# Moving one shared tile's second product ahead of the last batch's transposes, its neighbour's first product between transposes and gate logits, and one rstd two sends earlier

## Chip, cores and metric

The kernel runs on one core of one Trainium2 chip. The metric is the device time of one execution in microseconds; the median of several executions is given, with the lowest and the highest. Apart from these, one execution was recorded by the hardware profiler: its span runs from the first to the last recorded instruction, and its own device time is a little longer than its span. Times like "at 301.17" are microseconds from the span's start.

## What is computed

The reference is one transformer layer over B = 8 batches of S = 1024 tokens, D = 128 wide: a modulated layer norm, an attention whose weights are `exp(tanh(score * 1/distance))`, a gated residual, a second modulated layer norm, and a mixture of 8 experts with top 2 routing beside one shared expert:

```python
h = _layernorm(x) * (1 + ca) + sa
x = x + ga * attention(h, W, b)
h = _layernorm(x) * (1 + cb) + sb
logits = h @ Wg
top_vals, top_idx = top_k(logits, 2);  top_w = softmax(top_vals)
sparse = sum over the two experts e of top_w * (relu(h @ W1[e] + b1[e]) @ W2[e] + b2[e])
shared = relu(h @ Ws1 + bs1) @ Ws2 + bs2
out = x + gb * (sparse + shared)
```

## The kernel before, in words

The program is written out by hand for each engine; each engine runs its own list in order, and semaphores join them. The order in the source is the order on the engine. There are three stages.

1. **Attention**, batch by batch (b = 0 to 7). TensorE makes scores and values, VectorE scales and normalises, ScalarE does tanh and exp, GpSimd sends rows. While batch b is in attention, batch b-1 is put through its second layer norm and gate logits, and batch b-2 through the rest of its routing: the ranks within each expert, the row numbers ("slots"), and the sends.
2. **The front of the shared expert**, tiles 0 to 7 of 512 tokens (of 16), while the last batch (b = 7) finishes its norm, gate and routing. Everything around the change lies here. A tile n has an **up product** `shared_up(n)` (first matrix, 12 matmuls of 512 columns on TensorE, lines 1746 to 1748), a ReLU `relu(n, ...)` on ScalarE (line 968), and a **down product** `shared_down(n)` (second matrix, 32 matmuls of 128 columns, line 1954), whose result ScalarE copies out with `evacuate_shared(n)` (line 987). Before an up product its input is split in two parts: ScalarE makes the high part (line 958) and VectorE the low part (line 1285), both in functions called `split_x(n, ...)`. An up product also waits for the ReLU of the tile before it, since both use the same PSUM.
3. **The experts**: 47 tiles of 512 or 256 rows, taken from a table in device memory (`rows_x`) where each token's row has been sent to its expert's region, then the shared expert's tiles 8 to 15 and the sum.

The last batch's routing is one chain over four engines in stage 2. VectorE makes means and variances (`moments_2(7)`, line 1079). GpSimd makes 1/sqrt of the variance (`rstd_2(7)`, lines 555 and 557). VectorE normalises (`normalise_2(7)`, line 1169) into `rows_all`. TensorE transposes that (`transpose_h2(7, 0)` and `(7, 1)`, line 1729), ScalarE copies the two halves out with scale and shift (`stage_h2t`, line 849), and TensorE makes the gate logits (`gate_logits(7)`, line 1787). VectorE picks the two experts (`choose`, from line 1219) and counts them (`count_chosen`, to line 1242). TensorE makes the ranks (`ranks(7)`, lines 1793 and 1794), VectorE takes them (`take_ranks`, line 1252) and writes the slots (`assign`, to line 1277, after which `slots_ready` is raised). Then VectorE makes the table of tiles (`total_counts`, `large_tiles`, `small_tiles`, `small_table`, lines 1489 to 1483), for which TensorE adds up the counts (`total_ranks`, line 1968). `last_rows()` on VectorE (lines 1431 to 1433) makes the rows that are sent.

The rows go out as indirect DMAs of 128 rows each, issued by GpSimd (`send_next()`, line 577). After the attention 36 are left: 4 of batch 5, 16 of batch 6 and 16 of batch 7. The first of a batch waits for that batch's `slots_ready`. Three waits on `hidden_ready` (a count that each ReLU raises twice) stand between them; before the 16th, the 26th and the 30th: at 5, 9 and 12, that is after the first half of `relu(2)`, the first half of `relu(4)` and the second half of `relu(5)`. The sync engine (SP) loads the rows of the first three expert tiles (line 409) only when every send has landed. TensorE's first use of them is `transpose_rows(0, 0)` (line 2005), which stands after `shared_down(6)` and ahead of `shared_down(7)`.

Of the kernel before, what the change touches and what calls it, by code (L numbers as in the profile page):

```python
# [35 lines left out]
B, S, D = 8, 1024, 128  # L36
# [74 lines left out]
def adaln_moe(nc, x, c_t, wmod, w_att, b_att, wg, packs, out):  # L111
    with ExitStack() as ctx:
# [30 lines left out]
        w_shared = sb("w_shared", [P, PACK])  # L143
# [345 lines left out]
        def _(pool):  # L489
# [229 lines left out]
            def send_next():  # L719
                b, m = next(order)  # L720
                if m == 0:
                    pool.wait_ge(slots_ready, b + 1)
                if m == G:
                    pool.wait_ge(*((last_second, 1) if b == B - 1 else (second_rows, b + 1)))
                scatter(b, m)

            send_next()
            send_next()
            send_next()
            send_next()  # L730
            send_next()
            send_next()
            send_next()
            send_next()
            send_next()
            rstd_2(B - 1)
            send_next()
            send_next()
            send_next()
            send_next()  # L740
            send_next()
            send_next()
            pool.wait_ge(hidden_ready, 5)
            send_next()
            send_next()
            send_next()
            send_next()
            send_next()
            send_next()
            send_next()  # L750
            send_next()
            send_next()
            send_next()
            pool.wait_ge(hidden_ready, 9)
            send_next()
            send_next()
            send_next()
            send_next()
            pool.wait_ge(hidden_ready, 12)
            send_next()  # L760
            send_next()
            send_next()
            send_next()
            send_next()
            send_next()
            send_next()


            def send(i, pos, paced=True):

# [29 lines left out]
        def _(act):  # L800
# [46 lines left out]
            def stage_h2t(b, half, bank=misc[:, :]):  # L847
                act.wait_ge(h2t_ps_ready, 2 * b + half + 1)
                nc.scalar.activation(h2_t[:, b * S + half * 512:b * S + half * 512 + 512], bank, ACT.Identity,
                                     scale=mod_col[:, 3, b:b + 1], bias=mod_col[:, 1, b:b + 1]).then_inc(h2t_staged, 1)  # L850

            def gap_exponent(b):
                act.wait_ge(gap_ready, b + 1)
                nc.scalar.activation(gap_e[:, :], gap[:, :], ACT.Exp).then_inc(gap_exp, 1)
# [99 lines left out]
            def split_x(n, par, src):  # L954

                wait(act, up_ready, HALVES * (n - 1))
                rows = src.shape[-1]
                nc.scalar.activation(xt_hi[par][:, 0:rows], src, ACT.Copy).then_inc(x_hi_ready, 1)
# [5 lines left out]
            def relu(n, w, par, rows=TILE):  # L964
                for c in range(C):
                    if c % PART == 0:
                        act.wait_ge(up_ready, HALVES * n + c // PART + 1)
                    ins = nc.scalar.activation(hidden[par][:, c, 0:rows], score[:, c, 0:rows], ACT.Relu,  # L968
                                               bias=w[:, B1_AT + c:B1_AT + c + 1])
                    if c % PART == PART - 1:  # L970
                        ins.then_inc(hidden_ready, 1)

            def shared_rows(n):
                return h2_t[:, n * TILE:(n + 1) * TILE]
# [9 lines left out]
            def evacuate_shared(n):  # L984

                act.wait_ge(down_ready, n + 1)
                nc.scalar.activation(shared_rows(n), yacc[n % 2], ACT.Copy).then_inc(y_evac, 1)
# [3 lines left out]
            split_x(2, 0, shared_rows(2))  # L991
            relu(1, w_shared, 1)
            evacuate_shared(0)
            stage_h2t(B - 1, 0)
            stage_h2t(B - 1, 1, xt_ps[0])
            split_x(3, 1, shared_rows(3))
            split_x(4, 0, shared_rows(4))
            relu(2, w_shared, 0)
            gap_exponent(B - 1)
            evacuate_shared(1)  # L1000
            relu(3, w_shared, 1)
            split_x(5, 1, shared_rows(5))
            evacuate_shared(2)
            split_x(6, 0, shared_rows(6))
            relu(4, w_shared, 0)
            evacuate_shared(3)
            relu(5, w_shared, 1)
            split_x(7, 1, shared_rows(7))
# [61 lines left out]
        def _(dve):  # L1070
# [92 lines left out]
            def normalise_2(b, to=xhat2):  # L1163
                dve.wait_ge(ln2_rstd, b + 1)
                if to is xhat2:
                    wait(dve, ln2_h, b)
                    wait(dve, h2t_ps_ready, 2 * b)
                for g in range(G):
                    ins = nc.vector.tensor_scalar(to[:, g, :], res[:, bass.ds(b * G + g, 1), :].rearrange("p o d -> p (o d)"),  # L1169
                                                  moments2[:, g, 0:1], rstd2[:, g:g + 1], ALU.subtract, ALU.mult)  # L1170
                ins.then_inc(ln2_xhat, 1)
# [109 lines left out]
            def split_x(n, par, src):  # L1281

                dve.wait_ge(x_hi_ready, n + 1)
                rows = src.shape[-1]
                nc.vector.tensor_tensor(xt_lo[par][:, 0:rows], src, xt_hi[par][:, 0:rows].bitcast(F32), ALU.subtract).then_inc(x_split, 1)  # L1285
# [118 lines left out]
            def shared_rows(n):  # L1404
                return h2_t[:, n * TILE:(n + 1) * TILE]
# [115 lines left out]
            split_x(2, 0, shared_rows(2))  # L1521
            moments_2(B - 1)
            normalise_2(B - 1, last_xhat)
            last_rows()
            route_chain[B - 1] = choose(B - 1)
            count_chosen(B - 1, route_chain[B - 1])
            take_ranks(B - 1)
            split_x(3, 1, shared_rows(3))
            assign(B - 1)
            split_x(4, 0, shared_rows(4))  # L1530
            total_counts()
            large_tiles()
            split_x(5, 1, shared_rows(5))
            small_tiles()
            small_table()
            split_x(6, 0, shared_rows(6))
# [181 lines left out]
        def _(pe):  # L1718
# [59 lines left out]
            def transpose_h2(b, half, bank=misc, rows=xhat2):  # L1778
                pe.wait_ge(ln2_xhat, b + 1)
                if half and bank is misc:  # L1780
                    pe.wait_ge(h2t_staged, 2 * b + 1)
                misc_rows(rows, half, bank).then_inc(h2t_ps_ready, 1)
# [177 lines left out]
            def shared_up(n):  # L1960
                up(n, 0, n % 2, 0, first=(n == 0))
# [16 lines left out]
            shared_down(0)  # L1978
            shared_up(1)
            shared_up(2)  # L1980
            pe.wait_ge(rank_used, B - 1)
            transpose_h2(B - 1, 0, misc, last_xhat)
            transpose_h2(B - 1, 1, xt_ps[0], last_xhat)
            gate_logits(B - 1)
            shared_down(1)
            ranks(B - 1)
            shared_down(2)
            shared_up(3)
            total_ranks()
            shared_up(4)  # L1990
            shared_down(3)
            shared_up(5)
            shared_down(4)
# [97 lines left out]
```

## Time and profile before

| what | before |
|---|---|
| median of 3 executions | 650.17 us (649.95 to 651.16) |
| the profiled execution, own time | 649.77 us |
| its span | 648.0 us |
| TensorE (PE) busy | 611.2 us, 94% of the span |
| VectorE (DVE) busy | 460.6 us, 71% |
| ScalarE (ACT) busy | 401.9 us, 62% |
| GpSimd (POOL) busy | 344.2 us, 53% |
| granted TensorE clock, mean over the span | 0.987 of full |

How to read it: the profiled execution's own time is 1.77 us more than its span, for what lies around the recorded instructions. Busy times overlap, since the engines work side by side; an engine at 94% leaves little for the others to be waited for. The granted clock has two levels here, 1.00 and 0.50 of full; a figure between them is a mean over a stretch that holds both. In the rows, PE stands for TensorE's matmuls, DVE for VectorE, ACT for ScalarE, POOL for GpSimd and SPq for the sync engine's DMA queue. Starts of matmuls are recorded, and their ends modelled: a run of matmuls is best measured from its start to the start of what follows.

### The profile page before, as it was taken

The numbers are of one execution on the slowest core, as the hardware profiler recorded it, in microseconds if no ns is written. First come the engines' busy times: TensorE is split into PE (matmuls) and PEld (weight loads), VectorE is DVE, ScalarE is ACT, GpSimd is POOL, SyncE is SP. The second block draws the span as 40 slices with busy tenths as digits, with TensorE's granted clock in tenths as the row PEclk, the third lists the DMA queues.
The fourth block names the chain that finished last, engine by engine and source line by source line (L and its number), as shares of the span: only waits on it lengthen the run. The fifth ranks groups of instructions, "written<-read, shape, count | busy, mean of one in ns | idle before, by whom it ended". The sixth has DMA issues, their size and how long they took to land.

```text
span 648.0 us, 13360 instructions
## 1 busy us (share of the span) xinstructions
PE 611.2 (94%) x4311; PEld 557.7 (86%) x4311; DVE 460.6 (71%) x1403; ACT 401.9 (62%) x643; POOL 344.2 (53%) x341
## 2 busy tenths in 40 slices
PE   3898999999999998986999999999999999999995
PEld 2586988898889897885999999999999999999995
DVE  7889888898989898984632666776545545453788
ACT  3588787878787876554356555565655656555441
POOL 4541614766666666767560566666655556556000
PEclk9999999999999999987999999999999999999999
DMA  7140000111111110111166466556666666611982
GB/s 291 43 163 2 1 1 10 38 33 34 35 34 34 34 39 33 42 43 46 59 206 201 149 176 204 185 177 198 187 214 187 185 196 191 201 33 35 360 306 114
DMA packets 29885, 76.44 MB, mean 118 GB/s; under 512 B 7126, under 2 KB 11374, under 8 KB 29712
## 3 DMA queue, kind: packets, MB, share of 16 engines
q1 hardware_dynamic: 20480, 58.49, 27.8%
q0 software_dynamic: 8640, 16.93, 7.7%
q8 instruction: 23, 0.38, 0.3%
q10 hardware_dynamic: 720, 0.47, 0.2%
q14 instruction: 22, 0.18, 0.1%
HBM read 53.53 MB, written 23.24 MB: 118 GB/s over the span
## 4 chain that ended last, share of the span: by engine, by line
PE 49%; DVE 3%; issue 1%; ACT 0%; ACTq 0%
PE value L1954 24%; PE score L1746 7%; PE score L1748 7%; PE score L1747 7%; PE value L2005 2%; PE misc L1954 1%; PE misc L2005 1%; PE misc L1787 1%; PE value L2044 1%; DVE res L1659 0%; DVE rows_all L1169 0%; ACT work L968 0%; DVE rows_all L1657 0%; DVE rows_all L1658 0%; DVE rows_all L1655 0%
## 5 line engine op out<-in xcount | busy, mean ns | idle before, releaser
L781 POOL DMA_INDIRECT rows_z<-tile_y,tags x138 | 143.1, 1037 | 110.1 <-DVE tile_y L1571 48.6
L1746 PE MATMUL score<-h_hi,h_lo 128*128 128x512 f32 (+1 forms) x252 | 93.8, 372 | 2.1 <-DVE h_hi L1285 1.8
L1774 PE MATMUL value<-w_ring,work 128*128 128x129 f32 x768 | 93.5, 279 | 2.0 <-ACT work L841 1.9
L1774 PEld LDWEIGHTS value<-w_ring,work 128*128 128x128 f32 x768 | 91.1, 195 | 4.3 <-ACT work L841 2.5
L968 ACT ACTIVATE work<-score,w_ring 128x512 f32<-128x512 f32 (+1 forms) x96 | 53.1, 615 | 58.8 <-PE score L1748 57.2
L1748 PE MATMUL score<-h_hi,h_lo 128*128 128x512 f32 (+1 forms) x252 | 88.6, 352 | 0.0
L1747 PE MATMUL score<-h_hi,h_lo 128*128 128x512 f32 (+1 forms) x252 | 88.3, 350 | 0.0
L577 POOL DMA_INDIRECT rows_x<-work,slot x64 | 64.8, 1012 | 39.8 <-issue 15.2
L839 ACT ACTIVATE work<-work 128x1024 f32<-128x1024 f32 x64 | 67.2, 1050 | 26.6 <-DVE work L1182 26.4
L1182 DVE TENSOR_TENSOR work<-score,lw 128x1024 f32<-128x1024 f32 x64 | 76.5, 1214 | 1.8 <-PE score L1748 1.2
L1954 PE MATMUL value<-w_ring,work 128*128 128x128 f32 x640 | 75.4, 275 | 0.0
L1954 PEld LDWEIGHTS value<-w_ring,work 128*128 128x128 f32 x640 | 73.3, 192 | 0.0
L841 ACT ACTIVATE work<-work 128x1024 f32<-128x1024 f32 x64 | 67.8, 1059 | 2.0
L968 ACT ACTIVATE work<-score,rows_all 128x256 f32<-128x256 f32 (+1 forms) x92 | 43.8, 547 | 38.6 <-PE score L1748 37.8
L968 ACT ACTIVATE work<-score,w_shared 128x512 f32<-128x512 f32 x64 | 40.3, 684 | 41.0 <-PE score L1748 39.6
L1746 PE MATMUL score<-q_hi,h_lo 128*128 128x512 f32 x128 | 53.8, 420 | 4.8 <-DVE work L1182 4.3
L1289 DVE TENSOR_TENSOR h_lo<-w_ring,h_lo 128x512 fp32r<-128x512 f32 x24 | 16.6, 693 | 55.8 <-ACT h_lo L961 55.7
L1954 PE MATMUL value<-rows_all,work 128*128 128x128 f32 x464 | 55.4, 275 | 0.0
L1746 PEld LDWEIGHTS score<-h_hi,h_lo 128*128 128x128 f32 x252 | 47.6, 189 | 7.9 <-DVE rows_all L1191 1.9
L1954 PEld LDWEIGHTS value<-rows_all,work 128*128 128x128 f32 x464 | 53.6, 192 | 0.1
L1748 PEld LDWEIGHTS score<-h_hi,h_lo 128*128 128x128 f32 x252 | 47.4, 188 | 6.6
L1747 PEld LDWEIGHTS score<-h_hi,h_lo 128*128 128x128 f32 x252 | 47.7, 189 | 4.9
(253 smaller groups left out, 1218.2 us busy)
## 6 DMA issues: line engine op xcount, KB each, us to landing
w_ring<-packs SPq DMA_DIRECT2D x24, 578.0 KB, 3.8
rows_all<-packs SPq DMA_DIRECT2D x23, 578.0 KB, 3.9
lw<-rows_x SPq DMA_DIRECT2D x24, 260.0 KB, 3.5
res<-x SPq DMA_DIRECT2D x8, 512.0 KB, 6.0
h_t<-rows_z SPq DMA_DIRECT2D x3, 1024.0 KB, 9.7
mod<-mod_rows SPq DMA_DIRECT2D x1, 2560.0 KB, 10.0
rows_z<-tile_y,tags POOLq DMA_INDIRECT x142
rows_all<-rows_z SPq DMA_DIRECT2D x2, 1024.0 KB, 12.4
```

The source lines that it names most:

```text
L577: nc.gpsimd.indirect_dma_start(rows_x[:, :], bass.IndirectOffsetOnAxis(ap=slot[b % 2][:, k, g:g + 1], axis=0), (rows_1, rows_2)[k][b % 2][ ...
L781: nc.gpsimd.indirect_dma_start(rows_z[:, :], bass.IndirectOffsetOnAxis(ap=tags[pos][:, k, 0:1].bitcast(I32), axis=0), tile_y[par][:, k, :] ...
L839: nc.scalar.activation(prob[:, t % 4, :], prob[:, t % 4, :], ACT.Tanh).then_inc(tanh_done, 1)
L841: nc.scalar.activation(prob[:, t % 4, :], prob[:, t % 4, :], ACT.Exp).then_inc(exp_done, 1)
L968: ins = nc.scalar.activation(hidden[par][:, c, 0:rows], score[:, c, 0:rows], ACT.Relu, bias=w[:, B1_AT + c:B1_AT + c + 1])
L1182: nc.vector.tensor_tensor(prob[:, t % 4, :].rearrange("p (h n) -> p h n", h=2), score[:, 2 * (t % 2):2 * (t % 2) + 2, :], lw[:, at:at + S] ...
L1746: nc.tensor.matmul(out, a_lo, b_hi, start=True, stop=False)
L1747: nc.tensor.matmul(out, a_hi, b_lo, start=False, stop=False)
L1748: return nc.tensor.matmul(out, a_hi, b_hi, start=False, stop=True)
L1774: ins = nc.tensor.matmul(value[:, s // 3, c0:c0 + D + 1], prob[:, t % 4, s * P:(s + 1) * P], normal[b % 3][:, t, :], start=(t == 0 and s % ...
L1954: ins = nc.tensor.matmul(bank[:, k * D:(k + 1) * D], hidden[part][:, c, k * P:(k + 1) * P], w[:, W2_AT + c * D:W2_AT + (c + 1) * D], start ...
L2005: ins = nc.tensor.transpose(xt_ps[pos % 2][:, k * P:(k + 1) * P], tile_x[pos][:, k, 0:D], ident[:, :])
```

## The change

Only the order of work in stage 2 changes; no instruction is added or taken out (on ScalarE two splits that ran as a pair now stand apart). On TensorE `shared_down(1)` goes ahead of the last batch's transposes, `shared_up(3)` goes between the transposes and the gate logits, `shared_down(2)` goes ahead of the ranks, and `shared_up(4)` ahead of `total_ranks`. ScalarE and VectorE take their splits, ReLUs and copies in the order that this asks for. GpSimd issues 7 sends ahead of `rstd_2(7)` in place of 9, and 8 in place of 6 behind it. The new `for` loops write the same calls shorter.

```diff
@@ gpsimd @@
-            send_next()
...
+            for _ in range(7):
+                send_next()
             rstd_2(B - 1)
...
+            for _ in range(8):
+                send_next()
             pool.wait_ge(hidden_ready, 5)
...
@@ scalar @@
             evacuate_shared(0)
+            split_x(3, 1, shared_rows(3))
+            relu(2, w_shared, 0)
+            split_x(4, 0, shared_rows(4))
+            evacuate_shared(1)
             stage_h2t(B - 1, 0)
             stage_h2t(B - 1, 1, xt_ps[0])
-            split_x(3, 1, shared_rows(3))
-            split_x(4, 0, shared_rows(4))
-            relu(2, w_shared, 0)
-            gap_exponent(B - 1)
-            evacuate_shared(1)
             relu(3, w_shared, 1)
             split_x(5, 1, shared_rows(5))
+            gap_exponent(B - 1)
             evacuate_shared(2)
+            relu(4, w_shared, 0)
             split_x(6, 0, shared_rows(6))
-            relu(4, w_shared, 0)
             evacuate_shared(3)
@@ vector @@
             normalise_2(B - 1, last_xhat)
+            split_x(3, 1, shared_rows(3))
             last_rows()
+            split_x(4, 0, shared_rows(4))
             route_chain[B - 1] = choose(B - 1)
             count_chosen(B - 1, route_chain[B - 1])
             take_ranks(B - 1)
-            split_x(3, 1, shared_rows(3))
             assign(B - 1)
-            split_x(4, 0, shared_rows(4))
+            split_x(5, 1, shared_rows(5))
             total_counts()
             large_tiles()
-            split_x(5, 1, shared_rows(5))
             small_tiles()
@@ tensor @@
             shared_up(2)
+            shared_down(1)
             pe.wait_ge(rank_used, B - 1)
             transpose_h2(B - 1, 0, misc, last_xhat)
             transpose_h2(B - 1, 1, xt_ps[0], last_xhat)
+            shared_up(3)
             gate_logits(B - 1)
-            shared_down(1)
+            shared_down(2)
             ranks(B - 1)
-            shared_down(2)
-            shared_up(3)
+            shared_up(4)
             total_ranks()
-            shared_up(4)
             shared_down(3)
```

TensorE, from the end of `shared_up(2)` to the ranks, before. The names are the result and, behind the arrow, the two operands: `misc` and `value` from `ident,rows_all` are the transposes, `wg_sb` is the gate matrix, `value<-w_shared,work` is a down product, `misc<-prefix,before` the ranks. In brackets stand the semaphores waited for:

```order
L1748 MATMUL score<-h_hi,h_lo 128x512
L1729 MATMUL misc<-ident,rows_all 128x128 [waits ln2_xhat,rank_used]
L1729 MATMUL misc<-ident,rows_all 128x128 x3
L1729 MATMUL value<-ident,rows_all 128x128 [waits ln2_xhat]
L1729 MATMUL value<-ident,rows_all 128x128 x3
L1787 MATMUL misc<-wg_sb,h_t 128x8 [waits h2t_staged]
L1787 MATMUL misc<-wg_sb,h_t 128x8 x7
L1954 MATMUL value<-w_shared,work 128x128 [waits hidden_ready]
L1954 MATMUL value<-w_shared,work 128x128 x7
```

The same place in the change (its lines are numbered 27 lower), to the first matmuls of `shared_up(3)`:

```order
L1721 MATMUL score<-h_hi,h_lo 128x512
L1927 MATMUL value<-w_shared,work 128x128 [waits hidden_ready]
L1927 MATMUL value<-w_shared,work 128x128 x7
L1927 MATMUL value<-w_shared,work 128x128 [waits hidden_ready]
L1927 MATMUL value<-w_shared,work 128x128 x7
L1702 MATMUL misc<-ident,rows_all 128x128 [waits ln2_xhat,rank_used]
L1702 MATMUL misc<-ident,rows_all 128x128 x3
L1702 MATMUL value<-ident,rows_all 128x128 [waits ln2_xhat]
L1702 MATMUL value<-ident,rows_all 128x128 x3
L1719 MATMUL score<-h_hi,h_lo 128x512 [waits hidden_ready,x_split,w_split]
```

What moved: the whole down product of tile 1 now stands in front of the first transpose, and the transposes are followed by an up product and no longer by the gate logits.

GpSimd, around `rstd_2(7)`, before (`rows_x<-row,slot` is one send of batch 6's first copies):

```order
L577 DMA rows_x<-row,slot 67840x130 [waits slots_ready]
L577 DMA rows_x<-row,slot 67840x130 x4
L555 TENSOR_SCALAR rstd<-moments 128x8 [waits ln2_moments]
L557 TENSOR_TENSOR rstd<-rstd,minus_half 128x8 [waits ln2_pool_step]
L577 DMA rows_x<-row,slot 67840x130 x3
```

And in the change:

```order
L577 DMA rows_x<-row,slot 67840x130 [waits slots_ready]
L577 DMA rows_x<-row,slot 67840x130 x2
L555 TENSOR_SCALAR rstd<-moments 128x8 [waits ln2_moments]
L557 TENSOR_TENSOR rstd<-rstd,minus_half 128x8 [waits ln2_pool_step]
L577 DMA rows_x<-row,slot 67840x130 x5
```

Two sends have moved from in front of the rstd to behind it; their number is the same.

## Rows read from the trace of the kernel before

**Rows 1.** The page's part 2: clock granted in 40 equal slices, in tenths.
```profile
PEclk9999999999999999987999999999999999999999
```
**Rows 2.** TensorE in order of time: start, duration, line, result and operands, [idle before].
```profile
296.65 0.39 PE L1748 MATMUL score<-h_hi,h_lo 128*128 128x512 f32 x1
301.17 1.09 PE L1729 MATMUL misc<-ident,rows_all 128*128 128x128 f32 x4 [4.14 <-DVE rows_all L1169]
...
312.62 0.29 PE L1793 MATMUL misc<-prefix,before 128*128 128x8 f32 x2
...
312.98 3.82 PE L1954 MATMUL value<-w_shared,work 128*128 128x128 f32 x32
316.56 0.47 PE L1746 MATMUL score<-h_hi,h_lo 128*128 128x512 f32 x1
...
319.39 0.28 PE L1968 MATMUL misc<-carry,ones 128*128 128x8 f32 x2
...
345.03 0.60 PE L2005 MATMUL value<-ident,lw 128*128 128x128 f32 x4
```
**Rows 3.** Stretches: length, then busy time by engine (PE first), granted clock, DMA.
```profile
276.60:279.90 3.30, 3.22 (x15) 3.25 (x16) 3.13 (x31) 3.27 (x4) 2.48 (x3) 0.50 0.13 42
300.50:310.60 10.10, 8.56 (x39) 8.19 (x40) 6.97 (x36) 5.11 (x9) 7.68 (x8) 0.50 0.17 55
```
**Rows 4.** TensorE in order of time, batch 6's transposes and gate logits.
```profile
273.08 0.60 PE L1729 MATMUL misc<-ident,rows_all 128*128 128x128 f32 x4
274.55 1.95 PE L1787 MATMUL misc<-wg_sb,h_t 128*128 128x8 f32 x16 [0.87 <-ACT h_t L849]
```
**Rows 5.** ScalarE in order of time: `relu(1)`.
```profile
292.66 2.65 ACT L968 ACTIVATE work<-score,w_shared 128x512 f32<-128x512 f32 x4 [3.64 <-PE score L1748]
```
**Rows 6.** VectorE in order of time: norm, choice and tables of the last batch.
```profile
293.08 0.64 DVE L1079 BATCH_NORM_AGGREGATE moments<-stats 128x2 f32<-128x6 f32 x8
298.86 2.17 DVE L1169 TENSOR_SCALAR rows_all<-res,moments,rstd 128x128 f32<-128x128 f32 x8 [5.13 <-POOL rstd L557]
303.21 1.23 DVE L1431 TENSOR_TENSOR rows_all<-rows_all,mod 128x1024 f32<-128x1024 f32 x1 [2.18 <-issue]
...
307.61 0.22 DVE L1219 COPY logits<-misc 128x64 f32<-128x64 f32 x1 [0.78 <-PE misc L1787]
...
310.65 0.75 DVE L1242 TENSOR_TENSOR prefix<-prefix 128x64 f32<-128x64 f32 x3
313.17 0.22 DVE L1252 TENSOR_TENSOR place<-prefix,misc 128x64 f32<-128x64 f32 x1 [1.77 <-PE misc L1794]
...
316.13 0.17 DVE L1277 TENSOR_SCALAR token_no<-token_no 128x8 f32<-128x8 f32 x1
...
319.71 0.17 DVE L1489 TENSOR_TENSOR count<-misc,region_at 128x8 f32<-128x8 f32 x1 [2.68 <-PE misc L1968]
...
329.24 0.68 DVE L1285 TENSOR_TENSOR h_hi<-h_t,h_hi 128x512 fp32r<-128x512 f32 x1
```
**Rows 7.** GpSimd in order of time: the rstd, and sends of batches 6 and 7.
```profile
296.81 0.25 POOL L555 TENSOR_SCALAR rstd<-moments 128x8 f32<-128x8 f32 x1
...
311.88 0.96 POOL L577 DMA_INDIRECT rows_x<-rows_all,slot  x1 [0.30 <-issue]
316.58 1.28 POOL L577 DMA_INDIRECT rows_x<-work,slot  x1 [3.74 <-DVE token_no L1277]
...
324.74 0.96 POOL L577 DMA_INDIRECT rows_x<-work,slot  x1 [1.82 <-ACT work L968]
...
330.57 0.96 POOL L577 DMA_INDIRECT rows_x<-work,slot  x1 [0.98 <-ACT work L968]
...
338.14 0.96 POOL L577 DMA_INDIRECT rows_x<-work,slot  x1 [0.30 <-issue]
```
**Rows 8.** SP's queue: the loads of the first three expert tiles' rows.
```profile
340.82 1.37 SPq L409 DMA_DIRECT2D lw<-rows_x  x3
```
**Rows 9.** The same line: time to landing, for the first load alone.
```profile
DMA to landing us min/median/max: 2.8/2.8/2.8
```

More of the change, by code:

```diff
@@ L725, in send_next @@
                 scatter(b, m)
-            send_next()
[L728 to L735, printed above, removed]
-            rstd_2(B - 1)
[L737 to L742, printed above, removed]
-            pool.wait_ge(hidden_ready, 5)
[L744 to L753, printed above, removed]
+            for _ in range(7):
+                send_next()
+            rstd_2(B - 1)
+            for _ in range(8):
+                send_next()
+            pool.wait_ge(hidden_ready, 5)
+            for _ in range(10):
+                send_next()
             pool.wait_ge(hidden_ready, 9)
[L755 to L758, printed above, removed]
+            for _ in range(4):
+                send_next()
             pool.wait_ge(hidden_ready, 12)
[L760 to L766, printed above, removed]
+            for _ in range(7):
+                send_next()
             def send(i, pos, paced=True):
```

## Prediction

> **What bounds the kernel now.** I read the page first: TensorE is busy 94% of the span, and its clock sits at the full level but for two slices, the 18th and 19th [rows 1]. So TensorE's own list is the kernel's length, and what there is to win is where it waits or runs slowly. The timeline of TensorE over those slices shows the one long wait: `shared_up(2)` issues its last matmul at 296.65, and the next thing in the list, the last batch's transposes, starts at 301.17, after 4.14 us idle for VectorE's normalised rows [rows 2]. The stretches then show the second loss: from 300.5 to 310.6 the granted clock is 0.50, the 1.2 GHz level, while TensorE is busy for 8.56 of those 10.10 us [rows 3]. It fell after the idle stretch and rose during the down product that followed. From 312.98 on TensorE has no wait worth the name up to 345.03, where it transposes the first expert rows [rows 2]. VectorE's timeline names the cause of the wait: it has the moments at 293.72 but normalises only from 298.86, 5.13 us idle for GpSimd's rstd, and GpSimd starts that rstd at 296.81, because two more sends stood in front of it [rows 6, 7].
>
> Second comes the chain that could take over: slots of batch 7, 16 sends, the load of the first rows. The slots are ready at 316.30, the sends run from 316.58 to 338.14, SP loads the first rows at 340.82, they land 2.8 us later at 343.6 [rows 6 to 9]. TensorE wants them at 345.03. This chain has only 1.4 us of slack, so whatever TensorE gains beyond that counts only if the sends come forward too.
>
> **The change, part by part.** The sum goes against the profiled execution (649.77 us, 0.40 below the median of 650.17).
>
> *The rstd two sends earlier.* The last seven sends of batch 7 start at 330.57 to 338.14, six gaps, so 1.26 us each [rows 7]. Two fewer in front: the rstd starts at 296.81 - 2.52 = 294.3, just after the moments (293.72), so it does not wait. VectorE follows 2.05 us behind (296.81 to 298.86) and takes 2.17 [rows 6, 7]: the rows are ready at 298.5, not 301.0. The two sends go out after it. GpSimd's work up to its 20th send is the same and ends at 312.84 as before, and nobody waits for a single send of batch 6.
>
> *`shared_down(1)` first.* It needs `relu(1)`, ended at 295.31 [rows 5]. It starts at about 296.9 and takes what the next down product takes at the full level, 312.98 to 316.56 = 3.58 [rows 2]: to 300.5. The rows are then two microseconds old, so the 4.14 us wait is filled, and there is no idle stretch for the clock to fall after. What would follow it is late by nothing: the transposes start at 300.5 in place of 301.17.
>
> *Transposes, `shared_up(3)`, logits.* Four transposes are recorded at 0.60 us at the full level, with overlap [rows 4]; for eight I take 1.0 us (bounds 0.9 and 1.2): 301.5. The up product takes 316.56 to 319.39 = 2.83 [rows 2]: 304.3. It needs its input's low part, now made directly behind the normalising (0.68 us, as the split at 329.24 [rows 6]), at 299.2; and `relu(2)`, which ScalarE now does before it stages the transposes. That ReLU takes 2.65 like the first [rows 5] from about 297, so is done before 300, then one short split and one copy of about 0.6 each; the staging is not delayed. The staging of the halves now lies under the up product, where before TensorE waited 0.87 for it in batch 6 [rows 4]. Logits take 1.95 [rows 4]: to 306.3. VectorE has meanwhile done its three 1.23 us row operations and a split, begun when the transposes end: 301.5 + 3.7 + 0.7 = 305.9, just free. Its choice starts at 306.3, against 307.61 before. So the logits come earlier although 2.8 us of other work went in front of them.
>
> *Route chain.* 307.61 to 311.40 was 3.8 us [rows 6]: chosen at 310.1. `shared_down(2)` fills TensorE from 306.3 to 309.9, so the ranks wait some 0.2 us and start at 310.1; before they started at 312.62, behind the slow down product, 1.2 us after VectorE was ready. Ranks to `take_ranks` 0.55, and from there to the slots 3.13 less the split (about 0.6) that no longer stands between: 310.1 + 0.55 + 2.5 = 313.2 [rows 2, 6]. That is 3.1 earlier than 316.30, and GpSimd is free at 312.84 to use it [rows 7].
>
> *Sends.* From 316.58 to 338.14 are 21.56 us, in which GpSimd idles 1.82 and 0.98 for two ReLUs, 2.2 us beyond the usual 0.30 gaps [rows 7]. ScalarE and TensorE are ahead now, so both waits go (left in, they would cost 2.2). First send at 313.5, last at 313.5 + 19.4 = 332.9. SP loads 2.68 later, 335.5; the rows land 2.8 later, 338.3; TensorE starts at about 338.4 [rows 7 to 9].
>
> *TensorE to that place.* From 312.98 to 345.03 it did 32.05 us, of which one down and one up product now lie before the ranks: 32.05 - 3.58 - 2.83 = 25.64 [rows 2]. Ranks end at 310.5, so it arrives at 336.1, and **waits about 2.3 us for the rows**. The one tight point inside is `shared_up(6)`, which needs the split behind all tables. They took 319.71 to 329.24, less the split of tile 5 now ahead of them, 8.9 us [rows 6]; from 313.8 that gives 322.7, split done 323.4, and TensorE is there at 323.45. Up to 2.3 us late would still cost nothing.
>
> *Sum.* TensorE passes the first expert transposes at 338.4, not 345.03: **6.6 us gained** out of 8.9 on TensorE alone, since 2.3 are handed back at the new wait. Behind that place the work and its order are the same and its loads come forward by 5.3 us; TensorE is the bound there before and after, so nothing more is given back. 649.77 - 6.6 = 643.2; against the median, **643.6**. Bounds of the unknown parts: the wait for first rows can be 0.6 longer (a later landing) or 0.6 shorter, the eight transposes and the split at the tight point move it by 0.3: 642.7 to 644.6.
>
> **A rule against the row.** The clock stayed at full through short waits and fell after the 4.14 us one, but it also fell at about 276.5, after transposes, a 0.87 us wait and 1.95 us of logits [rows 3, 4], where TensorE had hardly been idle. The Trainium skill ("TensorE: Matmul & The Clock Gate", Part 1) says that the throttled state is the default and activity releases it. This case's trace agrees as far as it shows a fall after thin work. By that rule the new 2.3 us wait is itself a place where the clock may fall; the first rival prices this from rows.
>
> **Rivals.**
> 1. *The clock falls at the new wait.* The speaking row is the fall at 276.5; against it, the wait is shorter than 4.14 and dense work stands on both sides. A low stretch of 3.3 us [rows 3] costs half of it, 1.7: 645.2, chance 0.15. One as long as 10.1 us costs 5.1: 648.7, chance 0.04.
> 2. *The clock falls at the logits all the same*, as in batch 6. `shared_down(2)` at the low level then costs 1.6 more, the ranks and all sends come 1.5 later: 645.1, chance 0.08. Against it: there are no waits beside these logits now.
> 3. *No gain arrives.* The sends or the expert loads, not TensorE, set the pace after all, or the order on ScalarE makes TensorE wait where it did not: about 650, chance 0.06. Against it: GpSimd and SP are idle for long stretches around there, and each input worked out above is early.
> 4. *Slower.* The low level sets in at the new wait and holds into the expert tiles. It pays back the 6.6 us once it lasts more than 13.2 us; at twice the longest stretch seen, 20.2 us, it costs 10.1: 653.7, chance 0.03. The expert tiles are dense, which is where the level rose before.
>
> **Numbers.** The forecast itself has 0.64. A measurement of this kernel tells about 0.2%, 1.3 us, from no change. Faster by more: 0.64 + 0.15 + 0.04 + 0.08 = 0.91; same 0.06; slower 0.03. The range takes in the bounds and rivals 1 (short) and 2 with the same spread: 642.3 to 646.6.
>
> **What the profile after would show.** Transposes at about 300.5 with no wait ahead; clock 1.00 from 280 to 336; logits ending at 306.3; first send of batch 7 at 313.5 and last at 332.9 without a wait on ScalarE; SP's row loads at 335.5; a wait of about 2.3 us for DMA ahead of the first expert transposes. A slow stretch of the clock between 300 and 311, a send of batch 7 waiting for a ReLU, or a TensorE wait above 0.5 us before 336 would prove the step wrong to which it belongs.

## The result, and the profile after

| what | before | changed |
|---|---|---|
| median | 649.9 us (648.79 to 651.41, 12 runs) | 647.38 us (645.75 to 649.61, 12 runs) |
| ratio to before | | 0.9966 (95% interval 0.9954 to 0.9978) |
| the profiled execution, own time | 649.77 us | 649.44 us |
| its span | 648.0 us | 647.7 us |
| granted TensorE clock, mean | 0.987 | 0.982 |

The change makes the kernel 0.34% faster, 2.5 us by the medians. The forecast was 6.6 us (643.6, range 642.3 to 646.6), so the direction was right, and the size was wrong and outside the range. One later execution of the changed kernel took 1576.46 us and is left out everywhere below.

The profiled execution after is one of the slowest of its 12, so it has to be read in pieces. TensorE in order of time (start, duration, line, result and operands, [idle before]), from batch 6's logits to the second expert transposes; these answer to [rows 2, 4]:

```profile
274.40 2.43 PE L1760 MATMUL misc<-wg_sb,h_t 128*128 128x8 f32 x16 [0.87 <-ACT h_t L822]
...
299.24 3.74 PE L1927 MATMUL value<-w_shared,work 128*128 128x128 f32 x32
302.81 0.60 PE L1702 MATMUL misc<-ident,rows_all 128*128 128x128 f32 x4
303.24 0.60 PE L1702 MATMUL value<-ident,rows_all 128*128 128x128 f32 x4
...
306.42 1.85 PE L1760 MATMUL misc<-wg_sb,h_t 128*128 128x8 f32 x16
308.13 3.82 PE L1927 MATMUL value<-w_shared,work 128*128 128x128 f32 x32
312.15 0.39 PE L1766 MATMUL misc<-prefix,before 128*128 128x8 f32 x2 [0.20 <-DVE prefix L1215]
...
342.21 1.08 PE L1978 MATMUL value<-ident,lw 128*128 128x128 f32 x4 [3.66 <-DMA lw<-rows_x]
343.10 5.78 PE L1927 MATMUL value<-w_shared,work 128*128 128x128 f32 x32
348.71 0.38 PE L1978 MATMUL misc<-ident,lw 128*128 128x128 f32 x2
```

The reader sees the old wait of 4.14 us gone: `shared_down(1)` fills it and the transposes start behind it with no idle time. The wait has moved: 3.66 us for the first expert rows. The down product behind it takes from 343.10 to 348.71, 5.61 us, where the same product took 3.58 at the full level [rows 2].

The stretches of that execution (length, then busy time of PE, PEld, DVE, ACT and POOL, granted clock, DMA share, GB/s), which answer to [rows 3]:

```profile
275.90:282.60 6.70, 6.70 (x33) 6.70 (x33) 4.18 (x34) 5.09 (x8) 4.73 (x5) 0.51 0.18 55
286.00:289.30 3.30, 3.30 (x9) 2.60 (x8) 3.30 (x13) 1.26 (x2) 1.40 (x2) 0.50 0.12 40
298.90:302.80 3.90, 3.90 (x35) 3.82 (x34) 1.24 (x4) 2.60 (x5) 2.89 (x4) 1.00 0.15 51
302.80:340.40 37.60, 35.55 (x252) 32.62 (x250) 20.32 (x96) 19.87 (x33) 26.35 (x25) 1.00 0.38 124
340.60:347.20 6.60, 4.99 (x24) 5.02 (x25) 0.77 (x2) 0.60 (x1) 0.00 (x0) 0.50 0.89 281
```

The low stretch from 300.5 to 310.6 is gone, as forecast. One has come behind the new wait, 340.6 to 347.2. The two at 276 and 286 lie ahead of the first instruction that the change moves. They made everything behind them 2.3 us late in this execution (`shared_down(1)` at 299.24, not 296.9), and other executions of the same kernel do not have them (below).

GpSimd in order of time; these answer to [rows 7]:

```profile
295.31 0.27 POOL L555 TENSOR_SCALAR rstd<-moments 128x8 f32<-128x8 f32 x1
...
304.04 1.96 POOL L577 DMA_INDIRECT rows_x<-rows_all,slot  x1 [0.30 <-issue]
306.30 0.96 POOL L577 DMA_INDIRECT rows_x<-rows_all,slot  x1 [0.30 <-issue]
307.57 1.43 POOL L577 DMA_INDIRECT rows_x<-rows_all,slot  x1 [0.30 <-issue]
...
315.62 1.24 POOL L577 DMA_INDIRECT rows_x<-work,slot  x1 [0.30 <-DVE token_no L1250]
318.45 1.13 POOL L577 DMA_INDIRECT rows_x<-work,slot  x1 [1.58 <-issue]
...
324.93 1.45 POOL L577 DMA_INDIRECT rows_x<-work,slot  x1 [0.30 <-issue]
...
336.78 0.96 POOL L577 DMA_INDIRECT rows_x<-work,slot  x1 [0.30 <-issue]
```

The idle times before a send were 3.74, 1.82 and 0.98 us; none of these waits is left, so GpSimd waits for no other engine from batch 6's first send to batch 7's last. It still ends only 1.4 us earlier than before (338.14). Some sends last up to 1.96 us, not 0.96, and one idle time of 1.58 stands behind batch 7's first send. VectorE in order of time shows what ran when the long ones started:

```profile
303.94 1.23 DVE L1404 TENSOR_TENSOR rows_all<-rows_all,mod 128x1024 f32<-128x1024 f32 x1 [3.80 <-issue]
...
307.48 0.68 DVE L1258 TENSOR_TENSOR h_hi<-h_t,h_hi 128x512 fp32r<-128x512 f32 x1
...
324.87 1.28 DVE L1258 TENSOR_TENSOR h_hi<-h_t,h_hi 128x512 fp32r<-128x512 f32 x2
```

Each long send (304.04, 307.57, 324.93) starts just after a VectorE operation on two operands has started (303.94, 307.48, 324.87), and ends about one normal send after that operation does: 303.94 + 1.23 = 305.17, and 304.04 + 1.96 - 0.96 = 305.04.

### The profile page after: what moved, and what is told of

Its sections match the earlier page's. It is cut to its first block, busy times and chain, and to the rows that moved or that the text cites. A ratio compares the mean times of both kernels' runs of the same rounds, so it can differ in the third digit from the quotient of the medians.

```text
span 647.7 us, 13359 instructions
## 1 busy us (share of the span) xinstructions
PE 612.9 (95%) x4311; PEld 560.6 (87%) x4311; DVE 459.3 (71%) x1403; ACT 402.1 (62%) x643; POOL 344.9 (53%) x341
## 4 chain that ended last, share of the span: by engine, by line
PE 72%; DVE 15%; ACT 5%; issue 4%; POOL 3%; DMA 1%; DVEq 0%; ACTq 0%; POOLq 0%; SPq 0%
PE value L1927 23%; PE value L1747 12%; PE score L1719 10%; PE score L1721 9%; PE score L1720 9%; PE misc L1760 2%; DVE rows_all L1177 2%; PE value L1978 2%; DVE rows_all L1164 2%; POOL rows_x L577 1%; ACT work L814 1%; DVE work L1155 1%; DVE stats L1048 1%; ACT work L812 1%; PE misc L1702 1%
## 5 line engine op out<-in xcount | busy, mean ns | idle before, releaser
L1721 PEld LDWEIGHTS score<-h_hi,h_lo 128*128 128x128 f32 x252 | 47.7, 189 | 6.7
```

What stands on the lines that cost most here:

```text
L1721: return nc.tensor.matmul(out, a_hi, b_hi, start=False, stop=True)
```

## Experiments

All times of a job are from one chip, and each kernel's ratio is to the kernel before on that chip. The medians of the kernel before in the three jobs are 650.09, 649.73 and 650.04 us. A difference below 1 us between two variants is within what these intervals allow, and where two variants ran in different jobs the ratios are the safer thing to compare.

### Is the changed kernel's slow profile the rule?

> The changed kernel unaltered, for a second profile. Theory A (the new wait costs): TensorE again waits 3 to 4 us for the first expert rows and the clock is at 0.50 behind that wait for some 3 to 7 us; the median stays near 647.4. Theory B (chance: the low stretches ahead of the change, 275.9 to 282.7 and 286 to 289.4 in the first profile, made that execution and the median slow): those stretches lie elsewhere or are gone, the wait is about 2.3 us, and executions without them are near 643.5.

Measured: 647.38 us (five executions), ratio 0.9948 (0.9933 to 0.9963). In the second profile TensorE waited again:

```profile
342.81 0.99 PE L1978 MATMUL value<-ident,lw 128*128 128x128 f32 x4 [4.19 <-DMA lw<-rows_x]
348.48 0.38 PE L1978 MATMUL misc<-ident,lw 128*128 128x128 f32 x2
```

The clock was low behind the wait, for 3.4 us, and the early low stretches lay elsewhere (25.5 to 32.5 and 278 to 281.5). So the wait belongs to the changed kernel, and the stretches ahead of the change are chance. They widen the spread of both kernels, but explain no shortfall: no execution of 17 came below 645.2.

### Does the low clock behind the new wait cost the gain?

`keep_busy` and `keep_busy_half` put unneeded matmuls into the wait. They change no result of the kernel:

```diff
+            for _ in range(24):          # keep_busy_half: 12
+                nc.tensor.matmul(misc[:, 0:P], ident[:, :], ident[:, :], start=True, stop=True)
             transpose_rows(0, 0, True)
```

> The changed kernel with 24 unneeded matmuls of 128 columns (about 2.6 us at the full level) between shared_down(6) and the first expert transposes, so inside the new wait. Theory A: they delay nothing, since the rows come later still, and the clock stays at 1.00 through the transposes and shared_down(7); about 2.0 us less than the changed kernel, so near 645.3. Theory B: the clock was not the cost; no difference from 647.4, or up to 1 us more if the wait is shorter than 2.6 us.

> The changed kernel with 12 unneeded matmuls (2.7 us at the full level) inside the new wait; the 24 of the run before took 5.4 us and outlasted it. If the low clock behind the wait costs: TensorE still waits some 1 us for the rows, the transposes and shared_down(7) run at 1.00, the time is 1 to 2 us under the changed kernel's 647.4. If the cost is the late rows alone: no difference from 647.4.

Measured: 646.45 us, ratio 0.9947 (0.9933 to 0.9962), and 646.74 us, ratio 0.9959 (0.9944 to 0.9974). 24 matmuls took 5.4 us and filled the whole wait (each is recorded as two, as those of the down products are): the first transposes followed them without idle time, 2.76 us after SP had issued the load, and in the profiles with a wait that distance is 2.7 to 3.0. With 12, TensorE still waited, at the full level afterwards:

```profile
342.00 0.66 PE L1978 MATMUL value<-ident,lw 128*128 128x128 f32 x4 [2.53 <-DMA lw<-rows_x]
346.07 0.38 PE L1978 MATMUL misc<-ident,lw 128*128 128x128 f32 x2
```

First to second expert transposes take 4.07 us here, against 6.50 and 5.67 in the two profiles above. But much of that is taken back by the landing: from the last send to the second transposes it is 10.4 us here, 11.9 and 11.0 there. SP issued the load of the first rows 3.6 and 3.5 us behind the last send in these two profiles, where it was 2.5 in both profiles of the changed kernel; why is open. The medians move by 0.6 to 0.9, inside the intervals, so they do not show a cost of the low level. Single profiles do: `keep_busy` and `dve_one` (below) start the first expert transposes at 341.02 and 340.91 and the second at 345.03 and 346.58, and the two executions took 645.76 and 647.25 us. So a low stretch of 3.4 us costs about 1.5 us there, not the 4 that are missing.

### Which part of the change does the work?

`rstd_alone` is the kernel before with nothing but the rstd moved (7 sends ahead of it). `order_alone` is the changed kernel with the rstd back behind 9.

> The kernel before with only the rstd behind 7 sends in place of 9. Transposes 2.5 us earlier, the wait ahead of them 1.6 in place of 4.1 us. Theory A: slots of batch 7 come 2.5 us earlier, or more if the clock stays up (then down(1) is at full level too), but GpSimd is free only at 312.8 and the sends still wait for two ReLUs; TensorE gains 2.5 to 6.5 and hands back part at the first rows: 2 to 4 us less than before, 646 to 648, so about as good as the whole change. Theory B: 2.5 to 6.5 us less than before with nothing handed back.

> The changed order of TensorE, ScalarE and VectorE, but the rstd behind 9 sends as before. Theory S (GpSimd's chain of 32 sends and one rstd from batch 6's slots to the last send sets the rows, and it starts and lasts the same): the transposes wait 0.5 us, and the rows come when they came in the changed kernel; 647.4 within 1 us. Theory T (TensorE's own list sets the gain): the transposes are 0.5 us later, so 0.5 slower than the changed kernel; the two differ in whether TensorE's wait for the first rows shrinks by that 0.5.

Measured: `rstd_alone` 646.61 us (646.33 to 646.71), ratio 0.9947 (0.9934 to 0.9959); `order_alone` 646.36 us, ratio 0.9946 (0.993 to 0.9963). **Either part alone gives as much as both.** Their TensorE rows, of `rstd_alone`:

```profile
298.56 0.63 PE L1729 MATMUL misc<-ident,rows_all 128*128 128x128 f32 x4 [1.59 <-DVE rows_all L1169]
...
300.72 3.58 PE L1787 MATMUL misc<-wg_sb,h_t 128*128 128x8 f32 x16 [1.10 <-ACT h_t L849]
...
341.59 0.60 PE L2005 MATMUL value<-ident,lw 128*128 128x128 f32 x4
345.60 0.38 PE L2005 MATMUL misc<-ident,lw 128*128 128x128 f32 x2
```

SP's load of the first rows in `rstd_alone`:

```profile
337.20 1.37 SPq L409 DMA_DIRECT2D lw<-rows_x  x3
```

and TensorE's of `order_alone`:

```profile
300.92 0.63 PE L1702 MATMUL misc<-ident,rows_all 128*128 128x128 f32 x4 [0.53 <-DVE rows_all L1142]
...
340.44 0.66 PE L1978 MATMUL value<-ident,lw 128*128 128x128 f32 x4 [3.74 <-DMA lw<-rows_x]
346.11 0.38 PE L1978 MATMUL misc<-ident,lw 128*128 128x128 f32 x2
```

In `rstd_alone` TensorE is slower (it waits 1.59, the clock is low from about 300 to 307, the logits take 3.58) and reaches the first expert rows at 341.59 with no wait. In `order_alone` it is there 4.9 us earlier, at 336.7, and stands still for 3.74. The last send went out at 334.70 and 334.97, and SP issued the load of the first rows at 337.20 and 337.47. In `order_alone` the rows end TensorE's wait at 340.44, 2.97 later; by the same distance they were there at about 340.2 in `rstd_alone` (an estimate), and TensorE came 1.4 us after them. So no earliness of TensorE can bring the first transposes below about 340 in either kernel, which leaves `order_alone` 1.15 us ahead at that place, and the low level behind its wait takes that back: the second transposes start at 345.60 and 346.11.

### Is it GpSimd's chain?

`pool_late` adds one pow on GpSimd behind the 20th send, so just ahead of batch 7's first; `assign_first` lets VectorE write batch 6's slots ahead of `add_attended(7)`:

```diff
# pool_late
+            nc.gpsimd.tensor_tensor(scratch[:, 0:G], ones[:, 0:G], minus_half[:, 0:G], ALU.pow).then_inc(scratch_done, 1)
+            pool.wait_ge(scratch_done, 1)
# assign_first
-            add_attended(B - 1)
             assign(B - 2)
+            add_attended(B - 1)
```

> The changed kernel with one more pow of 8 columns on GpSimd (about 1.9 us with its wait) behind the 20th send. Theory S: the last send, the first rows and the end come 1.9 us later, 649.3. Theory T: GpSimd has slack, no difference.

> The changed kernel with VectorE's assign(6) ahead of add_attended(7), so that batch 6's slots, and with them GpSimd's chain of sends, start 1.2 us earlier. Theory S: the last send and the rows come up to 1.2 us earlier, 646.2, and TensorE waits less. Theory T: no gain, or a loss of up to 0.3 as the moments are not earlier.

Measured: `pool_late` 648.12 us, ratio 0.9979 (0.9968 to 0.999), 0.7 over the changed kernel. `assign_first` 645.24 us, ratio 0.9946 (0.9926 to 0.9966), 2.1 under it by the medians. Both go the way of the send chain, and their ratios lie clear of each other; but neither is shown to differ from the changed kernel, whose ratios of 0.9966 and 0.9948 have intervals that overlap one or both of theirs. The gain of `assign_first` is also not the sends' alone: in its profile the first transposes start 0.75 us earlier than in that of `dve_one` (340.16 against 340.91), and the clock stayed full behind a wait of 3.59 us, which makes another 1.6. `pool_late` loses less than its 1.9. Its GpSimd rows show why:

```profile
313.67 1.68 POOL L737 TENSOR_TENSOR scratch<-ones,minus_half 128x8 f32<-128x8 f32 x1
315.64 1.03 POOL L579 DMA_INDIRECT rows_x<-work,slot  x1 [0.29 <-POOL scratch L737]
317.21 0.96 POOL L579 DMA_INDIRECT rows_x<-work,slot  x1 [0.54 <-issue]
```

The first of batch 7's sends is the one at 315.64. Behind it stands an idle time of 1.6 to 2.0 us in every other profile of the changed order, and here it is 0.54, so most of the added work was paid for by a shorter pause. The pause is also missing in the kernel before, where GpSimd had just waited 3.74 us for the slots. It stands at the same place in `rstd_alone` (1.68) and `rstd_assign` (1.74), so it seems to come wherever sends ran with no wait above 0.6 us up to there. What GpSimd waits for stays open; the profile names only "issue".

### What makes sends long?

`dve_two` adds 8 two-operand additions on VectorE behind the last shared split, when it would be idle and sends are still going out; `dve_one` adds 8 copies at the same place (`tensor_copy` with `res[:, 0:6, :]` as its only operand, all else alike). The edit of `dve_two`:

```diff
             split_x(7, 1, shared_rows(7))
+            for i in range(8):
+                nc.vector.tensor_tensor(scratch[:, :].rearrange("p (g d) -> p g d", g=6), res[:, 0:6, :], res[:, 6:12, :], ALU.add).then_inc(scratch_done, 1)
+                dve.wait_ge(scratch_done, i + 1)
```

> The changed kernel with 8 unneeded additions of two operands (128x768) on VectorE behind the last shared split, while GpSimd issues the last sends of batch 7 and VectorE would be idle. Theory P (a send issued while VectorE runs a two-operand operation is held until that ends): sends of 0.96 us become up to 1.7 us, the last send comes 2 to 5 us later and with it the first rows and the end. Theory N (the long sends have another cause, such as the DMA queue): all these sends stay at 0.96 with steps of 1.26.

> The same with 8 copies (one operand, 128x768) in place of the additions. Theory P, if it is the second operand that collides: the sends stay at 0.96. If any VectorE operation collides, they lengthen as in the run with additions. Theory N: 0.96 in both.

One execution each: 650.5 us and 647.25 us. VectorE and GpSimd in order of time, of `dve_two`:

```profile
324.10 7.90 DVE L1514 TENSOR_TENSOR scratch<-res 128x768 f32<-128x768 f32 x8
```
```profile
325.32 1.56 POOL L579 DMA_INDIRECT rows_x<-work,slot  x1 [0.30 <-issue]
327.18 1.68 POOL L579 DMA_INDIRECT rows_x<-work,slot  x1 [0.31 <-issue]
329.16 1.68 POOL L579 DMA_INDIRECT rows_x<-work,slot  x1 [0.30 <-issue]
331.15 1.69 POOL L579 DMA_INDIRECT rows_x<-work,slot  x1 [0.30 <-issue]
333.14 0.96 POOL L579 DMA_INDIRECT rows_x<-work,slot  x1 [0.30 <-issue]
```

and of `dve_one`:

```profile
324.14 5.06 DVE L1514 COPY scratch<-res 128x768 f32<-128x768 f32 x8
```
```profile
325.36 0.96 POOL L579 DMA_INDIRECT rows_x<-work,slot  x1 [0.30 <-issue]
326.62 0.96 POOL L579 DMA_INDIRECT rows_x<-work,slot  x1 [0.30 <-issue]
327.88 0.96 POOL L579 DMA_INDIRECT rows_x<-work,slot  x1 [0.30 <-issue]
```

While the additions run, each send takes 1.56 to 1.69 us, and the first one after them takes 0.96 again. Under the copies they take 0.96. The last send moves from 335.47 to 338.19, and the wait for the first rows from 4.30 to 7.12 us. Theory P is shown for these additions: four sends in a row are long under them, the next is not, and copies at the same place leave them alone. It does not hold for every operation on two operands: in the kernel before, a send at 285.19 took 0.96 us beside the eight `SCALAR_TENSOR_TENSOR` of 128 columns that ran from 284.41 to 286.60.

### Versions that put the pieces together

`down_around` does the first half of `shared_down(7)` ahead of the first expert transposes and the second half behind them. `assign_down` is that with `assign_first`. `rstd_assign` is `rstd_alone` with `assign_first`.

> The changed kernel with the first half of shared_down(7) (16 matmuls, 1.8 us) ahead of the first expert transposes and the second half behind them, so that work of the kernel fills the new wait. Theory A: the wait falls from 3.7 to about 1.9 us, the clock mostly stays up, 1.8 us of work leave the path behind the rows; 3 to 4 us less than the changed kernel, near 644. The half behind the transposes may be too short to cover the split of the rows, which gives back up to 0.5. Theory B: 1.8 us at most, 645.6, and only if there is a wait to fill in most executions.

> The changed kernel with batch 6's assign earlier and half of shared_down(7) ahead of the first expert transposes. The send chain starts 1.2 us earlier and 1.8 us of TensorE's work leaves the path behind the rows: if both add up, 645.2 - 1.5 = 643.7; if the rows then arrive before TensorE is there, or the split of the rows shows behind the shorter half, 644.5 to 645.2.

> The kernel before with the rstd behind 7 sends and batch 6's assign earlier, TensorE's order as before. There TensorE reached the first expert transposes 1.5 us after the rows, so it is TensorE that bounds: no gain over the rstd's move alone (646.6), within 0.4, though the last send comes up to 1.4 us earlier. A gain of 1 us or more would say that the sends bound there too.

Measured: `down_around` 646.81 us (643.65 to 647.74), ratio 0.9944 (0.9925 to 0.9963). `assign_down` 644.88 us (641.58 to 649.64), ratio 0.9933 (0.9906 to 0.9959). `rstd_assign` 646.48 us (645.43 to 646.82), ratio 0.9939 (0.9923 to 0.9955). In its profile `down_around` still waited 3.78 us, not the 1.9 expected, with the clock low behind it, and won little. TensorE had done 1.8 us of `shared_down(7)` before that wait, but the last two sends took 3.4 and 3.0 us to land (2.3 each in the profile after), SP issued the load 3.20 us behind the last send in place of 2.5, and the rows came at 342.16 against 340.91 in `dve_one`. Why they landed later is open. With both, the wait nearly closes in the profiled execution of `assign_down` (641.58 us, which had no low stretch at all ahead of it):

```profile
338.57 0.66 PE L1978 MATMUL value<-ident,lw 128*128 128x128 f32 x4 [1.00 <-DMA lw<-rows_x]
340.85 0.38 PE L1978 MATMUL misc<-ident,lw 128*128 128x128 f32 x2
```

`assign_down` is the fastest by its median, 2.5 us under the changed kernel, but its interval overlaps that kernel's, so it is likely faster and not shown to be. `rstd_assign` gains nothing over `rstd_alone` (0.1 us), as expected, but it does not test that expectation: its first send was 0.4 us earlier (289.95 against 290.35) and its last one 0.5 later (335.19 against 334.70). That TensorE is the bound in both follows from the profiles, in which it reaches the first rows with no idle time.

### The chain over all profiles

| kernel | batch 6's first send | last send | between | wait for first rows | clock behind it |
|---|---|---|---|---|---|
| before | 290.44 | 338.14 | 47.7 | none | full |
| rstd_alone | 290.35 | 334.70 | 44.4 | none | full |
| rstd_assign | 289.95 | 335.19 | 45.2 | none | full |
| keep_busy | 289.43 | 334.67 | 45.2 | filled | full |
| assign_down | 288.30 | 333.39 | 45.1 | 1.00 | full |
| order_alone | 290.19 | 334.97 | 44.8 | 3.74 | low |
| changed | 291.48 | 336.78 | 45.3 | 3.66 | low |
| after_again | 292.08 | 337.49 | 45.4 | 4.19 | low |
| down_around | 290.64 | 336.12 | 45.5 | 3.78 | low |
| keep_busy_half | 290.53 | 335.66 | 45.1 | 2.53 | full |
| dve_one | 290.33 | 335.47 | 45.1 | 4.30 | low |
| assign_first | 289.40 | 334.84 | 45.4 | 3.59 | full |
| pool_late | 289.62 | 335.48 | 45.9 | 5.56 | low |
| dve_two | 290.28 | 338.19 | 47.9 | 7.12 | low |
| forecast | 290.44 | 332.9 | 42.5 | 2.3 | full |

"Between" holds GpSimd's own added pow in `pool_late`, and the forced long sends in `dve_two`.

## Why the prediction was right in direction and wrong in size

- **The rstd and `shared_down(1)`: right.** The rstd started directly behind the 7th send or the moments, whichever was later (295.31 in the profile after, where the early low stretches had moved it by about 1 us), and the transposes followed the down product with no wait. The low stretch that followed the old wait did not come back in any profile of the changed order.
- **TensorE to the ranks: right.** From the transposes to the ranks was forecast as 9.6 us (300.5 to 310.1) and measured as 9.34 (302.81 to 312.15), with the 0.20 us wait for VectorE's choice. In `down_around`, whose one early low stretch (276.5 to 280.5) is like that of the kernel before, the absolute times hold too: transposes 300.67, logits 304.29 and ranks 310.02, against 300.5, 304.3 and 310.1.
- **TensorE's arrival: right.** Forecast 336.1, in `down_around` 342.16 - 3.78 = 338.4 with 1.8 us of extra work in it, so 336.6. In the profile after it is 26.4 us behind the ranks, against 26.0 forecast. The tight split at `shared_up(6)` cost up to 0.66 us and, as said, nothing at the end, since TensorE waits later anyway.
- **"Sends": this step failed.** I had 16 sends at 1.26 us with both waits gone, 19.4 us, from 313.5, and "GpSimd's work up to its 20th send is the same and ends at 312.84". Together that is 42.5 us from batch 6's first send to the last of batch 7. Nine profiles with the changed order and neither added work on GpSimd nor extra additions on VectorE show 44.8 to 45.5, so **2.3 to 3.0 us were missing**. In the profile after they are two long sends of batch 6 (1.00 and 0.47 over 0.96), one of batch 7 (0.49), 0.45 on its first two, and the pause of 1.58 in place of 0.30: 3.7 us, of which about 0.8 had stood in my stretch already (a first send of 1.28, a short wait for the slots), and 2.8 are what the chain ran over. I took steps of 1.26 us from a stretch in which VectorE was idle. In the stretch that I read, the kernel before hid both: its three row operations started just after a send had, and its pause lay inside the 3.74 us wait. But its trace did show the collision, 7 us ahead of batch 6's first send. VectorE and GpSimd of the kernel before, in order of time:

```profile
283.38 0.68 DVE L1285 TENSOR_TENSOR h_hi<-h_t,h_hi 128x512 fp32r<-128x512 f32 x1
```
```profile
283.45 1.43 POOL L577 DMA_INDIRECT rows_x<-work,slot  x1 [0.30 <-issue]
```

  There are others, of 1.38 us at 271.40 and 1.31 at 287.74. The sum gave such sends nothing beyond the few tenths that stood in the stretch it took its steps from.
- **The wait at the first rows: right in kind, too small.** Forecast 2.3 us, measured 3.6 to 4.3 in five profiles with nothing added in front of it. It is what the late sends look like from TensorE.
- **Rival 1 came true, at 0.15 + 0.04 too low.** In seven of the eight profiles with a wait of 3.59 us or more the clock fell to the low level. In the profile after, the transposes and `shared_down(7)` then took 6.50 us, 2.5 more than before at the full level [rows 2]; that low stretch was 6.8 us long. Where it was 3.4 us, as in `after_again` and `dve_one`, it cost 5.67 - 4.01 = 1.7, as forecast for 3.3 us. But the wait it hung on was longer than the 2.3 us by which I judged it. The medians of the two fillers, 0.6 and 0.9 lower, do not show the cost by themselves.
- **The sum.** Of the 6.6 us in the profiled execution 1.4 went to the longer wait, 2.5 to the low level behind it, and 2.3 to low stretches ahead of the change, which leaves 0.4; its span shows 0.3. The last of these is chance. For the median a like execution is the better one to sum: `dve_one` has the same single early low stretch as the profile before (about 276 to 280), and its copies left the sends alone. There TensorE arrives 0.5 later than forecast (340.91 - 4.30 = 336.6), waits 2.0 longer, and needs 5.67 to the second transposes (346.58) where the full level takes 4.01, so 1.7 more: 6.6 - 0.5 - 2.0 - 1.7 = 2.4, and the medians say 2.5. The 0.5 and the 2.0 together are the late rows (340.91 against 338.4), so about 2.5 us were lost by the step "Sends" and 1.7 by the low level, which the sum held at nothing and rival 1 at a chance of 0.19.
- **Rivals 2, 3 and 4** did not come. Rival 3 asked the right question (do the sends set the pace after all?) and was waved off because GpSimd idled around there; those idle times were just what the change took away. What I did not see is that **2.5 us of rstd move alone already uses up nearly all that the sends can give** (all but about 1.4 us in `rstd_alone`), so that the reordering of TensorE buys 4.9 us of earliness that ends in a wait.

The Trainium skill ("SBUF — State Buffer", "SBUF: two separate sides") says that VectorE and GpSimd share a pair of SBUF ports as an exclusive lock, and that a VectorE operation of two SBUF inputs that starts first holds it to its end, but only against a GpSimd operation that reads SBUF. The sends are indirect and take their row numbers from `slot`, and for the additions this case's trace agrees: 1.68 us against 0.96. It does not agree with the part on copies, by which a single-precision copy in SBUF would keep GpSimd from issuing DMAs too: under 5.06 us of copies the sends stayed at 0.96. That it is this lock that holds the sends is not shown by any run here.

## What to carry to other kernels

When a change takes the waits out of a chain, price the chain again as one that runs without a break, and take the step of its parts from a stretch where the neighbours are as busy as they will be then: here the trace before had sends of 1.31 to 1.43 us in place of 0.96 beside a working VectorE (271 to 288 us), and the 1.26 us steps were read where it was idle. Find the second chain's total slack (here 1.4 us plus what its own waits hold) before adding up what the first chain gains. If one small part of a change reaches the second chain's limit, run that part alone: here two sends moved behind one rstd gave as much as the whole reordering, with a spread of 0.4 us over 5 executions, where the whole change had 3.9 over 12.

## What the runs showed of the hardware that was not expected

- An indirect DMA issued by GpSimd took 0.96 us by itself, and up to 1.96 us in the profile after when it was issued just after a two-operand multiplication, addition or subtraction of 512 to 1024 columns on VectorE had started. Copies with one operand of 768 columns (`dve_one`) did not touch it, nor did the `SCALAR_TENSOR_TENSOR` of 128 columns in the kernel before.
- A GpSimd pause of 1.6 to 2.0 us at one place in the list of sends, filled by other work or hidden in a wait where there was one. Its cause is open.
- Low clock stretches of 3.4 or 6.8 us, near 26, 276 and 286 us, came and went between executions, ahead of the first instruction that the change moves. The last batch's transposes started at 302.81 in the profile after, which had all three, and at 299.38 in that of `keep_busy`, which had none. They are likely a part of the spread of several microseconds that most of these kernels show; that was not tested by itself.
